# First attention's row maxima: 74-row products one bank at a time, against 32-row products in pairs read two banks at a time

**Profiler page.** One profiled execution on the slowest core, in us unless ns is written; L12 is line 12 of the kernel. 1 busy time (PEld: TensorE's weight loads), 2 busy tenths in 40 slices (PEclk: granted clock), 3 DMA queues, 4 the chain that ended last, 5 costly groups with the idle time before them and its releaser, 6 DMA issues. The chain is left out here.

```text
span 1084.2 us, 16645 instructions
## 1 busy us (share of the span) xinstructions
PE 904.8 (83%) x4904; PEld 517.0 (48%) x4904; DVE 833.5 (77%) x1880; ACT 675.2 (62%) x1472; POOL 411.2 (38%) x349
## 2 busy tenths in 40 slices
PE   3899999998799999999999999859897987886102
PEld 1577777776223333332333333236666875775101
DVE  5676666777778888887788888338869887947987
ACT  4788778874167777775677777837253875676120
POOL 4388778877240000000000000000277723780885
PEclk9899999999679999998999999969998999998555
DMA  4333331150522323222223220000012532451223
GB/s 147 74 74 74 74 73 31 39 112 1 181 38 42 63 41 67 41 51 46 45 41 49 46 46 2 2 18 1 11 49 79 143 98 52 89 112 50 29 27 97
DMA packets 80465, 63.78 MB, mean 59 GB/s; under 512 B 8114, under 2 KB 76800, under 8 KB 80128
## 3 DMA queue, kind: packets, MB, share of 16 engines
q1 hardware_dynamic: 69120, 54.39, 22.3%
q0 software_dynamic: 11264, 8.43, 4.5%
HBM read 37.74 MB, written 24.46 MB: 57 GB/s over the span
## 5 line engine op out<-in xcount | busy, mean ns | idle before, releaser
L905 DVE TENSOR_REDUCE mx<-banks 128x1 f32<-128x512 f32 x492 | 311.4, 685 | 60.5 <-PE banks L1026 59.3
L985 ACT ACTIVATE probs<-banks 128x512 f32<-128x512 f32 x512 | 274.2, 601 | 124.2 <-PE banks L1026 124.1
L1026 PE MATMUL banks<-ks,qs 74*128 74x512 bf16 x492 | 196.3, 401 | 1.9 <-DVE identb L895 1.4
L1026 PE MATMUL banks<-qs,ks 74*128 74x512 bf16 x512 | 194.7, 387 | 3.2 <-ACT probs L985 2.9
L1026 PE MATMUL banks<-probs,vw 128*32 128x512 f32 x1024 | 139.9, 619 | 14.2 <-ACT oT L991 12.5
L1403 POOL DMA_INDIRECT x_all<-ys,index x64 | 116.7, 1823 | 79.5 <-DMA ys<-yg 56.9
L541 ACT ACTIVATE w<-banks,C 128x128 f32<-128x128 f32 x384 | 109.9, 374 | 51.9 <-PE banks L621 51.2
L1026 PEld LDWEIGHTS banks<-ks,qs 74*128 74x128 bf16 x492 | 48.4, 99 | 158.0 <-DVE mx L905 117.5
L875 POOL COPY vw<-v_all 128x512 f32<-128x512 f32 (+1 forms) x8 | 4.9, 610 | 300.0 <-PE banks L1026 298.1
L1390 POOL DMA_INDIRECT xs<-rows,index x64 | 74.0, 1156 | 82.6 <-DVE gate_hi L1517 63.8
L314 POOL TENSOR_TENSOR w<-w 128x512 f32<-128x512 f32 x64 | 82.0, 1282 | 53.4 <-ACT w L541 47.4
(11 more groups left out here) (240 smaller groups left out, 1684.7 us busy)
## 6 DMA issues: line engine op xcount, KB each, us to landing
ks<-qk_parts SPq DMA_DIRECT2D x48, 192.0 KB
qs<-qk_parts SPq DMA_DIRECT2D x144, 64.0 KB
qk_parts<-split SPq DMA_DIRECT2D x48, 128.0 KB, 2.4
xs<-zrow SPq DMA_DIRECT2D x10, 580.5 KB, 7.5
xg<-xs SPq DMA_DIRECT2D x22, 258.0 KB, 3.4
ys<-yg SPq DMA_DIRECT2D x22, 256.0 KB, 2.4
w<-in_w SPq DMA_DIRECT2D x2, 2048.0 KB, 10.8
x_all<-in_x SPq DMA_DIRECT2D x8, 256.0 KB, 6.5
```

Source lines behind the costliest of these rows:

```text
L905: v.tensor_reduce(mx[:, o, u:u + 1], s_bank[slot(par, o, u)], AX.X, ALU.max).then_inc(s_free, 1)
L985: act.activation(probs[:, s % 2, j, :], e_bank[slot(par, o, s * QUAD + j)], ACT.Exp, scale=SCALE).then_inc(exp_done, 1)
L1026: return nc.tensor.matmul(out, lhsT, rhs, start=start, stop=stop)
```

**Timings so far.**

| | us |
|---|---|
| time, median of 3 runs | 1079.03 (1073.9 to 1085.73) |
| the profiled execution | 1085.93, span 1084.2 |
| TensorE busy in the span | 904.8 (83%) |
| VectorE busy in the span | 833.5 (77%) |
| ScalarE busy in the span | 675.2 (62%) |
| VectorE, maxima in block two (L905), 492 instructions | 311.4, 685 ns each |
| ScalarE, exponentials (L985), 512 instructions | 274.2, 601 ns each |
| in 400 to 460: TensorE, VectorE, ScalarE busy | 57.68, 51.35, 43.01 of 60, granted clock 1.00 |

**Reference program.**

```python
def _L0_attn_ref(x, w_qkv, w_proj, b_proj):      # 16 heads of 8
    qkv = (x @ w_qkv).reshape(b, s, 3, N_HEADS, HEAD_DIM)
    q, k, v = jnp.moveaxis(qkv, 2, 0)
    scores = jnp.einsum('bqhd,bkhd->bhqk', q, k) * SCALE
    attn = jax.nn.softmax(scores, axis=-1)
    out = jnp.einsum('bhqk,bkhd->bqhd', attn, v).reshape(b, s, d)
    return out @ w_proj + b_proj
...
xn = _layernorm(x, axis=-1)
x = x + _L0_attn_ref(xn, ...) + _L0_ffn_ref(xn, ...)
```

**Modification.**

`score` drops from 74 rows to 32: the four products of the two leading parts (high and middle) of queries and keys. Four heads lie in one tile of 128 partitions, 32 rows each, so that the two scores of a pair use different groups of rows. The scores are issued as a pair, then the two `shifted`; one VectorE instruction reads both banks of the pair. The scores get a ring of 4 banks, `shifted` a ring of 2. All 32 units of the first octet are done in block one, 12 more than before. The leading parts are stored a second time to DRAM and loaded into a tile of their own; some tiles of block one move into space that block two uses later.

```diff
-EARLY = 20
+QUAD = 4
+TERMS = 4
+RG = P // QUAD
+LEADS = 2
+EARLY = OCT * NT
...
+def gather_leading(sp, m, b, par, o):
+
+    s = m["lead_loaded"][par][o]
+    quads = slice(o * OCT // QUAD, (o + 1) * OCT // QUAD)
+    for x, t in enumerate((m["ql"], m["kl"])):
+        rows = m["leading"][b, x, quads] if isinstance(b, int) else m["leading"][bass.ds(b, 1), x, quads].rearrange("a q p n -> (a q) p n")
+        sp.dma_start(t[:, par, quads, :], rows.rearrange("q p n -> p q n")).then_inc(s, 16)
...
-    STORES = 16 * 2 * PARTS
+    STORES = 16 * 2 * (PARTS + TERMS)
...
+                    for c in range(2):
+                        for k in range(2):
+                            at = (2 * c + k if w == 0 else 2 * k + c) * HD
+                            to = m["leading"][b, w].rearrange("q (j r) n -> (q j) r n", j=QUAD)[:, at:at + HD, :]
+                            sp.dma_start(to, split[:, w, c, :]).then_inc(parts_stored, 16)
...
-    RING = 3
+    E_RING, S_RING = 2, 4
...
-            def maxima(b, par, o, s, js=range(QUAD)):
-
-                for j in js:
-                    u = s * QUAD + j
-                    n = (2 * b + o) * UNITS + u
-                    v.wait_ge(s_full, n + 1)
...
-                    v.tensor_reduce(mx[:, o, u:u + 1], s_bank[slot(par, o, u)], AX.X, ALU.max).then_inc(s_free, 1)
+            def maxima(b, par, o, s, js):
+
+                u = s * QUAD + js[0]
+                n = (2 * b + o) * UNITS + u
+                v.wait_ge(s_full, n + 2)
...
+                v.tensor_reduce(mx[:, o, at:at + NT + 1:NT], banks[:, E_RING + k:E_RING + k + 2, :], AX.X, ALU.max).then_inc(s_free, 2)
...
             def first():
-                for s in range(EARLY // QUAD, STEPS):
-                    maxima(0, 0, 0, s)
                 split_maxima(0, 0)
                 for s in range(LEAD):
-                    maxima(0, 0, 1, s)
+                    for js in ((0, 1), (2, 3)):
+                        maxima(0, 0, 1, s, js)
...
+                quad, t = o * OCT // QUAD + s // NT, s % NT
                 for j in js:
                     u = s * QUAD + j
-                    h, t = o * OCT + u // NT, u % NT
-                    ge(pe, s_free, readers(par, o, b, u))
-                    mm(s_bank[slot(par, o, u)], qs[0:ROWS + 2, par, h, t * P:(t + 1) * P], ks[0:ROWS + 2, par, h, :]).then_inc(s_full, 1)
+                    g = slice(j * RG, (j + 1) * RG)
+                    if j == js[0]:
+                        ge(pe, s_free, readers(S_RING, b, o, u + 1))
+                    last = mm(s_bank[slot(S_RING, par, o, u)], ql[g, par, quad, t * P:(t + 1) * P], kl[g, par, quad, :])
+                last.then_inc(s_full, 2)
...
-                    if j != 2:
-                        ge(pe, exp_done, readers(par, o, b, s * QUAD + j))
+                    ge(pe, exp_done, readers(E_RING, b, o, s * QUAD + j))
...
-                    for j in range(QUAD):
+                    for js in ((0, 1), (2, 3)):
                         if s < STEPS - LEAD:
                             if more1:
-                                score(b + o, (pb + o) % 2, 1 - o, s + LEAD, [j])
+                                score(b + o, (pb + o) % 2, 1 - o, s + LEAD, js)
                         elif more2:
-                            score(b + 1, 1 - pb, o, s + LEAD - STEPS, [j])
-                        shifted(b, pb, o, s, [j])
-
-                        if j == 1:
+                            score(b + 1, 1 - pb, o, s + LEAD - STEPS, js)
+                        shifted(b, pb, o, s, js)
+
+                        if js[0] == 0:
                             if s > 0:
                                 values(b, pb, o, s - 1)
```

More of the change, by code:

```diff
@@ L151, in prepare_and_mix @@
     x_high, x_low = sb("x_high", [P, 2, NTOK], F32R), sb("x_low", [P, 2, NTOK], F32R)
-    split = sb("split", [P, 2, PARTS, NTOK], BF16)
-    xa = sb("xa", [DA, NTOK])
+    split = m["lead"][:, :, 1, 0:PARTS, :]
+    spare = m["qs"][:, 1, :, :].bitcast(F32).rearrange("p h n -> p (h n)")
+    xa, C3T = spare[0:DA, 0:NTOK], spare[0:L + 1, NTOK:2 * NTOK]
     Z = sb("Z", [P, NT * NR, L])
@@ L161, in prepare_and_mix @@
     C = sb("C", [P, 3, NT * NR, L])
-    C3T = sb("C3T", [L + 1, NTOK])
     banks = ctx.enter_context(nc.psum_tensor("banks0", [P, 8, NTOK], F32))
@@ L267, in _ @@
                     sp.wait_ge(parts_stored, STORES)
+                    gather_leading(sp, m, 0, 0, 0)
                     for o in range(2):
                         gather_stacks(sp, m, 0, 0, o)
+                    gather_leading(sp, m, 0, 0, 1)
             sp.wait_ge(parts_stored, STORES * NB)
@@ L434, in low_hidden, with first_maxima @@
                 v.tensor_tensor(hT_low[i % 2], h_bank_g, hT_high[i % 2].bitcast(F32), ALU.subtract).then_inc(hT_low_ready, 1)
-            def first_maximum(u):
-                v.wait_ge(m["s_full"], u + 1)
-                v.tensor_reduce(m["mx"][:, 0, u:u + 1], prep_bank[u % 2], AX.X, ALU.max).then_inc(m["s_free"], 1)
+            def first_maxima(u):
+                v.wait_ge(m["s_full"], u + 2)
+                at = (u // (QUAD * NT) * QUAD + u % QUAD) * NT + u // QUAD % NT
+                v.tensor_reduce(m["mx"][:, 0, at:at + NT + 1:NT], banks[:, 0:2, :], AX.X, ALU.max).then_inc(m["s_free"], 2)
             def prepare(b, s):
@@ L475, in _ @@
                         prepare(b, s)
-                    if b >= NB and unit < EARLY:
-                        first_maximum(unit)
-                        unit += 1
                     if k == 1 and g in before_second.values():
                         low_hidden(JOBS[g + 1][1])
+                    if b >= NB:
+                        unit += 1
+                        if unit % 2 == 0:
+                            first_maxima(unit - 2)
                     if kinds[BANKS * g + k] == "T":
@@ L486, in _ @@
                         add_bank(g, k)
+            for u in range(unit, EARLY, 2):
+                first_maxima(u)
             add_sum(NTILE - 1)
@@ L709, in first_scores @@
                 if u == 0:
-                    pe.wait_ge(m["stack_loaded"][0][0], 16 * LOADS)
-                    pe.wait_ge(ones_put, 32)
+                    pe.wait_ge(m["lead_loaded"][0][0], 16 * LEADS)
                 if u < 2:
                     pe.wait_ge(bank_free[u], 4 * NB)
[L714 to L717, removed]
+                elif u % 2 == 0:
+                    pe.wait_ge(m["s_free"], u)
+                quad, t, j = u // (QUAD * NT), u // QUAD % NT, u % QUAD
+                g = slice(j * RG, (j + 1) * RG)
+                last = mm(prep_bank[u % 2], m["ql"][g, 0, quad, t * P:(t + 1) * P], m["kl"][g, 0, quad, :])
+                if u % 2 == 1:
+                    last.then_inc(m["s_full"], 2)
             def prepare(b, s):
@@ L760, in _ @@
                         prepare(b, s)
-                    if b >= NB and unit < EARLY:
-                        first_scores(unit)
+                    if b >= NB:
                         unit += 1
+                        if unit % 2 == 0:
+                            first_scores(unit - 2)
+                            first_scores(unit - 1)
+            for u in range(unit, EARLY):
+                first_scores(u)
             sum_second(NTILE - 1, turned)
@@ L776, in attend @@
     x_all, v_all, ident = m["x_all"], m["v_all"], m["ident"]
-    qk_parts = m["qk_parts"]
-    QUAD = 4
     UNITS = OCT * NT
@@ L781, in attend @@
     LEAD = 3
-    qs, ks, vw, zero, one = m["qs"], m["ks"], m["vw"], m["zero"], m["one"]
+    qs, ks, ql, kl, vw = m["qs"], m["ks"], m["ql"], m["kl"], m["vw"]
     wproj = sb("wproj", [P, P])
@@ L795, in attend @@
     banks = ctx.enter_context(nc.psum_tensor("banks1", [P, 8, NTOK], F32))
-    RING = 3
-    e_bank = [banks[:, i, :] for i in range(RING)]
-    s_bank = [banks[:, RING + i, :] for i in range(RING)]
+    E_RING, S_RING = 2, 4
+    e_bank = [banks[:, i, :] for i in range(E_RING)]
+    s_bank = [banks[:, E_RING + i, :] for i in range(S_RING)]
     o_bank, misc = banks[:, 6, :], banks[:, 7, :]
     w_loaded, w1_loaded, w2_loaded, filled = sem("w_loaded1"), sem("w1_loaded"), sem("w2_loaded"), sem("filled1")
-    stack_loaded = m["stack_loaded"]
+    stack_loaded, lead_loaded = m["stack_loaded"], m["lead_loaded"]
     m_loaded = [sem("m_loaded0"), sem("m_loaded1")]
@@ L817, in ge, with slot, readers @@
             eng.wait_ge(s, value)
[L819 to L828, removed]
+    def slot(ring, par, o, u):
+        return ((2 * par + o) * UNITS + u) % ring
+    def readers(ring, b, o, u):
+        return (2 * b + o) * UNITS + u - ring + 1
     def rounds(eng, first, octet, last):
@@ L852, in first @@
             def first():
+                put_maxima(0, 0, 0)
                 sp.dma_start(m["w2"][:, :], m["w2_d"]).then_inc(w2_loaded, 16)
@@ L856, in first @@
                 sp.dma_start(m["w1"][:, :], m["w1_d"]).then_inc(w1_loaded, 16)
-                put_maxima(0, 0, 0)
             def octet(b, pb, o, more1, more2):
@@ L862, in octet @@
```

(50 more changed lines are left out.)

**Effect.** The kernel now needs 1.8% more time.

The changed kernel takes 1096.14 us (median of 4 runs, 1095.73 to 1097.79), the kernel before beside it 1076.47: a ratio of 1.0182, 95% interval 1.0144 to 1.0220, so it is slower by 1.4 to 2.2%, some 20 us. Ratios leave out executions that took over 1.5% longer than the fastest of the same kernel.

A forecast was written before the change was run, and what follows sets the result against it. TensorE's order was taken to bound block two, and after the change a loop through ScalarE's exponentials. Steps +12, last octet +3 and start -5 made about 10 us, less overpricing: 1086 us, range 1060 to 1106.

The forecast's parts named there:

- the loop: Block two: with two `shifted` banks TensorE waits for ScalarE twice a step; 3.04 us, with form changes 3.15 to 3.3.
- run side by side: Scores in block two: if a pair does so, two score slots of about 0.22 us leave TensorE's step.
- the term for the start: Start of block two: 12 maxima leave, 7 us go, about 2 come back in block one; -5 us.
- The loop's term: Block two: steps of 3.2 to 3.35 us against 3.17, 4 to 20 us more over some 120 steps; +12 summed.
- the last octet: Block two's octet without scores: held by the same loop, some 3 us more.
- its own sum of 10: Whole kernel: +12 + 3 - 5, about 10 us, less what was overpriced, giving 1086 us.

**Why the prediction was right on the loop and short in its size.**

The forecast was 1086 us, about 7 above the time before, with a chance of 0.42 on slower by over 1% and 0.58 on no change or faster. Measured were 1096.14 and a loss of 1.8%, some 20 us above the kernel before: nearly three times the forecast loss, and inside the range that was given only because that was wide (1060 to 1106).

**The main cause is the third bank that `shifted` lost.** With two banks, `shifted` of a unit must wait until the exponential two units back has read its bank. So a loop goes from `values` to the next pair of scores (1.00 us), over the pair (0.32), from `shifted` to the start of its exponential (0.42), over two exponentials on ScalarE (1.09), the bank handed back to TensorE (0.06) and the next `shifted` (0.31) to `values` again: 3.20 us. The prediction had this loop, and priced a bare step, from one `values` to the next with no transpose or copy between them, at 3.15 to 3.3 us where TensorE's order alone had taken 2.83. It was 3.20. The old kernel with nothing changed but the division of the banks had bare steps of 3.10 us and was 1.2% slower, some 13 us. And the changed kernel with the pair of scores moved behind `shifted` in the second half of each step, so out of the loop, had bare steps of 2.89 us: its 96 steps in the middle took 301.5 us, where the changed kernel took 316.4 and the kernel before 303.5 (without its second stretch at half clock). No work and no bank was saved there; only the place in the order changed. That kernel took 1074.66 us, level with the kernel before (ratio 0.9979, 0.9936 to 1.0021), but of the 21 us that it gained on the changed kernel only some 18 are the loop, 116 steps at 0.155; a shorter stretch at half clock gave about 10, and a start of block two that was 2.5 us later, among other things, took some back.

More banks alone would not have brought the step back to 2.83. `values` waits for all four exponentials of its step, so by a sum of the same terms (no run had it) 1.00 + 0.32 + 0.42 + 1.09 + 0.06 = 2.89 us lie between two `values` however many banks there are. In the kernel before this path was 1.22 + 0.42 + 1.09 us and the hand-over, just inside the 2.83 of TensorE's order.

**The pair does run side by side, but saves little.** From the start of two 32-row scores to that of the next product are 0.32 us, where two 74-row scores take 0.44; with 74-row scores in the same places the bare step was 3.32 instead of 3.20 and the kernel took 1102.92 us. What a pair saves is eaten in part by changing form: from a 74-row product to the next of the same form is 0.22 us, from the pair to `shifted` 0.32, from two `shifted` to the next pair 0.54. So a change of form costs about 0.1 us here. The Trainium skill, TensorEngine Tiling (Array Packing), Key Properties, says that changing the tiling mode drains TensorE; the 0.1 us fit this, though no run shows the drain itself. In PSUM Bottleneck, the same page of the Trainium skill says that PSUM evacuation may become the bottleneck once tiling has sped TensorE up. Here the step does wait for the exponentials, which read PSUM, but it did so with 74-row scores and no tiling too (3.10 us), so it was the division of the banks that brought this wait.

**The step of the prediction that failed is the term for the start**: finding all maxima of the first octet in block one was to give 5 us. Of it the first part held: the first `shifted` of block two came 6.2 us earlier (290.80 against 296.96). But TensorE then stayed at half clock for 32.4 us instead of 12.4, and a step at half clock is 4.87 us (304.52 to 309.39, `values` to `values`). From the first `shifted` to the copy at the middle of the third octet the kernel before took 69.8 us and the changed one 78.8; 20 steps at 0.125 more explain 2.5 of these 9, and 6.4 are left for the clock. With 74-row scores for the first batch entry alone, full clock was back after 6.5 us, the same stretch took 70.6 us and the kernel 1089.08. So the term was 0 and not -5. The prediction had not asked what the new form of the scores would do while the clock was low.

**The loop's term was a little small too**: 12 us had been written for the steps and 3 for the last octet, and they came to about 15 and 2.6. The 96 steps in the middle took 316.4 us against 303.5 in the kernel before (310.2 there with its second stretch at half clock, which costs 6.7); with the 20 steps before them that is 116 x 0.13. With -6.2 and +6.4 at the start it makes +18 of the 20 measured; 2 are not assigned. The prediction had also taken 3 us off its own sum of 10, without a row for it.

**Still open**: what sets the length of the stretch at half clock. These lengths come from one trace of each kernel, and executions of one kernel can differ: with a third bank for each ring they took 1092.66 us at a mean granted clock of 0.916 up to 1130.04 at 0.880. For the changed kernel and the one with 74-row scores at the start the executions without a trace agree with the reading, by their mean granted clocks: 0.922 to 0.927 for the first, 0.931 to 0.940 for the other. The kernel with the pair behind `shifted` keeps its 32-row pairs and was back at full clock 5.6 us after its first `shifted` all the same, so 32 rows alone don't do it. And a third bank for each ring, which should have opened the loop, brought the bare step only to 3.03 us and the time to 1.5% above the kernel before: VectorE, which then reads bank by bank, became the next wait (0.25 us before a pair), and much of the rest is, by an estimate from the granted clocks, more time at half clock (94 us after the first `shifted` in the one trace, of an execution that took 1130.04).

**What to carry to other kernels.**

Count a PSUM ring in latencies, not in banks: with n banks, the product n units on waits for the instruction that reads this one, and whatever TensorE does between that reader's input and the next use stands in the loop. Before giving a bank away, write down the loop through the reader (here 1.00 + 0.32 + 0.42 + 1.09 + 0.06 + 0.31 us) and compare it with the engine's own order (2.83). If the loop is the longer one, first move work that nobody waits for out of it and into the gap, as putting one pair of scores behind `shifted` did here for about 18 us.

**What the runs showed of the hardware that was not expected.**

TensorE, busy by the record, stayed at half clock for 32.4 us after the first `shifted` with 32-row pairs between its 74-row products, against 12.4 us in the kernel before and 6.5 with 74-row scores at that place. With the same pairs and three banks for each ring it stayed there for 94 us in one execution, and with the second pair of each step behind `shifted` for 5.6. Two 32-row products in different groups of rows took 0.39 us together by the record, as long as one 74-row product (0.38). A small transfer issued behind 4 MB of weights in the same queue landed 12.4 us after its issue (283.87 to 296.27), so that 6 us of earlier work were worth nothing.
